# New engine orders for an adaLN transformer layer, with the SBUF-to-SBUF scatters issued by SyncE and ten loads issued later

**Profile.** How to read it: one execution, slowest core, us unless ns; L and a number is a source line. 1 busy time by engine, 2 the same in 40 slices (tenths; PEclk the granted TensorE clock), 3 DMA queues, 4 the chain that set the end, 5 groups by cost and what they waited for, 6 DMA issues and landing times.

```text
span 243.0 us, 4910 instructions; the slowest of 8 cores (236.0 to 243.0 us)
## 1 busy us (share of the span) xinstructions
PE 200.2 (82%) x1757; PEld 161.4 (66%) x1757; DVE 158.3 (65%) x383; ACT 130.4 (54%) x239; POOL 67.2 (28%) x84
## 2 busy tenths in 40 slices
PE   7379398108988759999599979979999799999995
PEld 2279376106567525887267767659986797899995
DVE  7269296807898946898478867936585544366353
ACT  8852342323777616564478578964485229815240
POOL 2355042270432210433012213405234215504200
PEclk9759857855799965999779999996899689999999
DMA  4976728980041730038200410050004200010101
GB/s 115 307 222 154 163 73 279 283 213 1 3 119 53 192 75 0 4 87 261 53 5 8 106 32 1 15 130 3 3 3 121 60 3 5 3 45 0 47 0 43
DMA packets 16404, 19.96 MB, mean 82 GB/s; under 512 B 1916, under 2 KB 14428, under 8 KB 16092
## 3 DMA queue, kind: packets, MB, share of 16 engines
q1 hardware_dynamic: 10652, 11.89, 17.9%
q10 hardware_dynamic: 5728, 7.76, 11.6%
HBM read 7.57 MB, written 1.05 MB: 35 GB/s over the span
## 4 chain that ended last, share of the span: by engine, by line
PE 54%; DMA 16%; ACT 8%; DVE 7%; issue 6%; SPq 4%; ACTq 3%; POOL 2%; DVEq 0%; POOLq 0%
PE bank L1217 21%; DMA k_st_A<-rot_c_k 9%; PE bank L1435 8%; PE bank L1385 7%; DMA q_st_B<-rot_c_c 4%; SPq L447 4%; PE bank L1318 4%; PE bank L1336 4%; PE bank L1394 3%; PE bank L1262 3%; ACTq L447 2%; DVE mx_A L1003 2%; PE bank L1349 2%; DMA q_st_B<-k_st_A 2%; PE bank L1362 2%
## 5 line engine op out<-in xcount | busy, mean ns | idle before, releaser
L770 ACT ACTIVATE probs<-bank 128x512 f32<-128x512 f32 (+1 forms) x96 | 49.7, 601 | 27.9 <-PE bank L1385 12.6
L1003 DVE TENSOR_REDUCE mx_A<-bank 128x2 f32<-128x512 f32 x64 | 39.5, 683 | 23.1 <-PE bank L1318 23.1
L1318 PE MATMUL bank<-k_st_A,q_st_A 64*128 64x256 f32 x128 | 17.6, 406 | 19.8 <-DMA k_st_A<-rot_c_k 18.3
L1318 PEld LDWEIGHTS bank<-k_st_A,q_st_A 64*128 64x128 f32 x128 | 13.1, 274 | 26.9 <-DMA k_st_A<-rot_c_k 19.3
L798 ACT ACTIVATE h_f<-bank,small_t 128x256 f32<-128x256 f32 x32 | 13.4, 471 | 30.7 <-PE bank L1217 27.1
L1385 PE MATMUL bank<-probs,v_a 128*32 128x256 f32 x256 | 21.4, 462 | 1.1 <-ACT probs L770 1.1
L1217 PE MATMUL bank<-t_hi_C,w_hi 128*128 128x256 f32 x64 | 19.6, 306 | 0.0
L1217 PE MATMUL bank<-t_lo_C,w_hi 128*128 128x256 f32 x64 | 19.0, 297 | 0.0
L1217 PE MATMUL bank<-t_hi_C,w_lo 128*128 128x256 f32 x64 | 18.9, 296 | 0.0
L1435 PE MATMUL bank<-w_hi,h_hi 128*128 128x256 f32 x64 | 18.8, 294 | 0.0
L594 POOL TENSOR_TENSOR w_lo<-stage,w_hi 128x512 fp32r<-128x512 f32 x11 | 14.1, 1293 | 16.8 <-DVE w_hi L895 13.5
(11 more groups left out here) (180 smaller groups left out, 516.9 us busy)
## 6 DMA issues: line engine op xcount, KB each, us to landing
stage<-in_w ACTq DMA_DIRECT2D x2, 1024.0 KB, 10.8
q_st_A<-rot_h_q SPq DMA_DIRECT2D x12, 128.0 KB
q_st_B<-rot_h_c SPq DMA_DIRECT2D x10, 128.0 KB, 2.5
lnw_s<-in_lnw SPq DMA_DIRECT2D x2, 512.0 KB, 9.1
k_st_A<-rot_h_k SPq DMA_DIRECT2D x8, 128.0 KB
k_st_A<-rot_h_k ACTq DMA_DIRECT2D x8, 128.0 KB
out_x<-xr SPq DMA_DIRECT2D x8, 128.0 KB, 1.9
q_st_B<-rot_h_c ACTq DMA_DIRECT2D x6, 128.0 KB, 3.1
```

The source lines that it names most:

```text
L770: s_.activation(probs[0:rows, PROBS[f"{s}{k}"][bt], :], bank(f"{s}shift{k}", bt)[0:rows, :], ACT.Exp, scale=SCALE).then_inc(p_done[s].sem, 1)
L1003: v.reduce_max(mx["A"][:, t, par, pair:pair + 2], bank(f"Ascore{k}", bt).rearrange("p (a n) -> p a n", a=2), AX.X).then_inc(mx_done["A"].s ...
L1318: last = mm(o[par][:, j * L:(j + 1) * L], q_st[f"A{bt % 2}"][r, 2 * c + j, t * P:(t + 1) * P], k_st[bt % 2][r, 2 * c + j, :], start=True, ...
```

**Starting point.**

- median of 3 runs: 245.63 us
- the profiled execution's own time: 244.77 us
- its span (slowest core; all cores 236.0 to 243.0): 243.0 us
- PE (TensorE matmul) busy: 200.2 us, 82%
- DVE (VectorE) busy: 158.3 us, 65%
- ACT (ScalarE) busy: 130.4 us, 54%
- POOL (GpSimd) busy: 67.2 us, 28%
- DMA: 19.96 MB; queue shares 17.9% and 11.6%
- the chain that ended last: PE 54%, DMA 16%, ACT 8%, DVE 7%, issue 6%, SyncE's queue 4%, ScalarE's queue 3%

**Reference program.**

```python
xn = _adaln(x, noise_emb, ln1_w, ln1_b)
q, k, v = jnp.split(xn @ qkv_w.T, 3, axis=-1)      # q, k through _rope, per head
x = x + _attn(q, k, v) @ sa_out_w.T                # layer A
xn = _adaln(x, noise_emb, ln2_w, ln2_b)
q = _rope(xn @ q_w.T); k = _rope(context @ k_w.T); v = context @ v_w.T
x = x + _attn(q, k, v) @ ca_out_w.T                # layer B
xn = _adaln(x, noise_emb, ln3_w, ln3_b)
h = jax.nn.gelu(xn @ ffn_w1.T + ffn_b1, approximate=False)
x = x + (h @ ffn_w2.T + ffn_b2)                    # layer C
```

**Patch.** The lists of all five engines are written in a new order, with new PSUM banks and probability slots to match (not shown). The mathematics, the tiles and the sizes of the DMAs stay as they are. All scatters move into SyncE's list, those of the context keys ahead of batch 1. Ten loads are now on ScalarE, in two groups: input 2, wsa, norm weight 1 and wcq behind a wait for the landed scatters of batch 0, and input 3, wca, norm weight 2, the bias, w1 and w2 behind a wait for the landed row maxima of batch 0. PE projects k ahead of q, and transposes batch 1 ahead of the context's values. Some of the splitting moves between VectorE, ScalarE and GpSimd (`context_high`, `context_keys_low`, `values_self`, `outputs`, `zero_keys`, the table of weight splits).

```diff
 HIGHS = {
-    "act": (("k", 0), ("v", 0), ("ck", 0), ("cv", 0), ("cq", 0), ("sa", 0), ("w1", 1), ("w1", 3), ("w1", 2),
-             ("w2", 0), ("w2", 2),),
-    "dve": (("q", 0), ("w2", 1), ("ca", 0), ("w2", 3), ("w1", 0),),
+    "act": (("k", 0), ("ck", 0), ("sa", 0), ("w2", 2), ("w2", 0), ("w2", 1),),
+    "dve": (("q", 0), ("v", 0), ("cv", 0), ("cq", 0), ("ca", 0), ("w1", 3), ("w1", 0), ("w1", 2), ("w2", 3),
+             ("w1", 1),),
 }
...
             load_input(0); load_small(); load_norm_weight(0); load_weight("q"); load_weight("k"); load_rope()
             load_weight("v"); load_context(); load_weight("ck"); load_weight("cv"); load_input(1)
-            load_norm_weight(1); load_weight("sa"); clear_rows(0, "A"); ones_rows(0); clear_rows(0, "B")
-            ones_rows(1); clear_rows(1, "A"); ones_rows(2); stack_queries_high(0, "A", "q", 1)
-            stack_queries_low(0, "A", "q", 0); stack_keys_high(0, 0); stack_keys_low(0, 0)
-            stack_queries_high(1, "A", "q", 1); stack_queries_low(1, "A", "q", 1); stack_keys_high(1, 0)
-            stack_keys_low(1, 0); max_rows(0, "A"); stack_context_keys(0, 0); clear_rows(2, "A")
-            stack_context_keys(0, 1); max_rows(1, "A"); stack_context_keys(1, 1)
-            stack_queries_high(2, "A", "q", 1); stack_queries_high(2, "A", "q", 0); stack_keys_high(2, 1)
...
+            clear_rows(0, "B"); clear_rows(0, "A"); clear_rows(1, "A"); ones_rows(0); ones_rows(1); ones_rows(2)
+            stack_keys_high(0, 1); stack_keys_high(0, 0); stack_keys_low(0, 0); stack_queries_high(0, "A", "q", 0)
+            stack_queries_low(0, "A", "q", 0); stack_keys_low(0, 1); stack_queries_low(0, "A", "q", 1)
+            stack_queries_high(0, "A", "q", 1); stack_context_keys(0, 0); stack_context_keys(1, 0)
+            stack_context_keys(1, 1); stack_context_keys(0, 1); stack_keys_high(1, 0); stack_keys_high(1, 1)
+            stack_queries_high(1, "A", "q", 1); stack_queries_low(1, "A", "q", 0)
+            stack_queries_low(1, "A", "q", 1); stack_keys_low(1, 1); stack_queries_high(1, "A", "q", 0)
+            stack_keys_low(1, 0); max_rows(0, "A"); clear_rows(2, "A"); max_rows(1, "A")
+            stack_queries_high(2, "A", "q", 1); stack_queries_low(2, "A", "q", 1)
...
-            value_columns(); identity(); identity_rounded(); ones_source(); power(0, "A"); weight_low("q", 0)
-            context_low(); weight_low("ck", 0); rotated_low(0, "q"); weight_low("cv", 0); power(1, "A")
...
+            identity(); ones_source(); value_columns(); identity_rounded(); zero_context_keys(0); power(0, "A")
+            weight_low("k", 0); weight_low("ck", 0); context_low(); power(1, "A"); rotated_low(0, "k")
+            split_low(1, "A"); context_keys_low(); weight_low("sa", 0); rotated_low(1, "k"); rotated_low(1, "q")
...
-            def hold_loads(name):
-                act.wait_ge(ld_weight[name], 16)
+            def hold_loads(signal, value):
+                act.wait_ge(signal, value)
...
-            zero_queries("A0"); zero_context_keys(1); zero_queries("B"); zero_queries("A1"); zero_keys(1)
-            norm_product_copy(0); modulate(0, "A"); weight_high("k", 0); weight_high("v", 0); context_high()
-            weight_high("ck", 0); weight_high("cv", 0); rotated_high(0, "q"); stack_queries_high(0, "A", "q", 0)
-            rotated_high(0, "k"); stack_keys_high(0, 1); stack_queries_low(0, "A", "q", 1); stack_keys_low(0, 1)
-            values_cross(0); values_cross(1); values_cross(2); normalise(1, "A"); values_cross(3); hold_loads("sa")
-            load_weight("cq"); modulate(1, "A"); split_high(1, "A"); load_norm_weight(2); load_input(2)
-            weight_high("cq", 0); load_weight("ca"); load_weight("w1"); load_bias(); load_weight("w2")
-            norm_product_copy(1); load_input(3); weight_high("sa", 0); rotated_high(1, "q")
-            stack_queries_high(1, "A", "q", 0); rotated_high(1, "k"); stack_keys_high(1, 1)
-            stack_queries_low(1, "A", "q", 0); stack_keys_low(1, 1); norm_product_copy(2); weight_high("w1", 1)
-            weight_high("w1", 3); max_copy(0, "A"); weight_high("w1", 2); weight_high("w2", 0)
...
+            zero_queries("A1"); zero_queries("B"); zero_keys(1); zero_keys(0); normalise(0, "A")
+            norm_product_copy(0); weight_high("k", 0); modulate(0, "A"); split_high(0, "A"); weight_high("ck", 0)
+            rotated_high(0, "k"); values_self(0); rotated_high(0, "q"); modulate(1, "A"); split_high(1, "A")
+            for k in range(4):
+                values_cross(k)
+            hold_loads(*stacked["A"].at(0)); load_input(2); load_weight("sa"); load_norm_weight(1)
+            load_weight("cq"); weight_high("sa", 0); rotated_high(1, "k"); rotated_high(1, "q")
+            norm_product_copy(1); max_copy(0, "A"); hold_loads(*m_rows["A"].at(0)); load_input(3)
+            load_weight("ca"); exps(0, "A", 0); load_norm_weight(2); load_bias(); load_weight("w1")
+            for k in range(1, 6):
                 exps(0, "A", k)
-            outputs(0, "A", 0)
-            for k in range(10, 16):
+            load_weight("w2")
...
-            zero_keys(0); zero_context_keys(0); statistics(0, "A"); variance(0, "A"); gain_offset()
-            normalise(0, "A"); weight_high("q", 0); gamma_beta(0); split_high(0, "A"); split_low(0, "A")
-            weight_low("k", 0); weight_low("v", 0); rotate(0, "q"); rotate(0, "k"); statistics(1, "A")
-            values_self(0); variance(1, "A"); rotated_low(0, "k"); rotate_context_keys()
...
+            zero_queries("A0"); statistics(0, "A"); variance(0, "A"); gain_offset(); zero_context_keys(1)
+            weight_high("q", 0); weight_low("q", 0); gamma_beta(0); weight_high("v", 0); split_low(0, "A")
+            weight_low("v", 0); context_high(); statistics(1, "A"); rotate(0, "k"); variance(1, "A")
+            rotate(0, "q"); normalise(1, "A"); rotated_low(0, "q"); weight_high("cv", 0); weight_low("cv", 0)
+            rotate_context_keys(); context_keys_high()
+            for k in range(4):
                 maxima_self(0, k)
-            rotate(1, "q"); rotate(1, "k")
-            for k in range(10, 16):
+            rotate(1, "k"); rotate(1, "q")
+            for k in range(4, 16):
                 maxima_self(0, k)
-            negate(0, "A"); weight_low("w1", 1); gamma_beta(1); gamma_beta(2)
-            for k in range(8):
+            negate(0, "A"); statistics(2, "A"); weight_high("cq", 0); gamma_beta(1)
+            for k in range(5):
                 maxima_self(1, k)
-            weight_high("w2", 1); weight_high("ca", 0); statistics(2, "A")
-            for k in range(8, 12):
+            variance(2, "A")
+            for k in range(5, 12):
                 maxima_self(1, k)
...
-            norm_product(0); norm_transpose(0, "A"); norm_product_turn(0); project(0, "q"); project(0, "k")
-            project_values(0); project_context_keys(0); project_context_keys(1); norm_product(1)
+            norm_product(0); norm_transpose(0, "A"); norm_product_turn(0); project(0, "k"); project(0, "q")
+            project_values(0); project_context_keys(0); project_context_keys(1); norm_transpose(1, "A")
             for k in range(4):
                 project_context_values(k)
-            scores_self(0, 0); scores_self(0, 1); norm_transpose(1, "A")
-            for k in range(2, 6):
-                scores_self(0, k)
-            project(1, "q"); scores_self(0, 6); project(1, "k"); norm_product(2); norm_product_turn(1)
-            scores_self(0, 7); norm_product_turn(2); max_transpose(0, "A")
+            scores_self(0, 0); scores_self(0, 1); scores_self(0, 2); project(1, "k"); project(1, "q")
+            scores_self(0, 3); scores_self(0, 4); norm_product(1); scores_self(0, 5); scores_self(0, 6)
+            scores_self(0, 7); norm_product_turn(1); max_transpose(0, "A"); scores_self(1, 0); scores_self(1, 1)
+            scores_self(1, 2); shifted_self(0, 0); shifted_self(0, 1); scores_self(1, 3); scores_self(1, 4)
+            scores_self(1, 5); shifted_self(0, 2); shifted_self(0, 3); weighted(0, "A", 0); norm_product(2)
+            shifted_self(0, 4); shifted_self(0, 5); weighted(0, "A", 1); shifted_self(0, 6); shifted_self(0, 7)
+            norm_product_turn(2); weighted(0, "A", 2); scores_self(1, 6); scores_self(1, 7); norm_transpose(2, "A")
...
+            hidden(0, 3); feed_forward_out(0, 0); max_transpose(2, "B"); output_product(1, "B"); project(3, "c")
+            shifted_cross(2, 0); shifted_cross(2, 1); feed_forward_out(0, 1); weighted(2, "B", 0)
...
```

More of the change, by code:

```diff
@@ L134 @@
[L134 to L151, removed]
+    "AlnT": (1, 0, 5, 4),
@@ new lines @@
+    "AmT": (6, 2, 4, 7),
+    "AoT": (6, 5, 0, 6),
+    "Aon0": (3, 5, 3, 0),
+    "Aon1": (1, 7, 6, 7),
+    "Aout": (0, 6, 2, 2),
+    "Apv0": (5, 1, 6, 5),
+    "Apv1": (4, 3, 0, 2),
+    "Ascore0": (4, 5, 1, 2),
+    "Ascore1": (0, 7, 5, 4),
+    "Ascore2": (2, 1, 7, 5),
+    "Ascore3": (6, 4, 2, 3),
+    "Ascore4": (7, 3, 0, 2),
```

(197 more changed lines are left out.)

257 lines of the change are left out of this document (74 added, 183 removed).

**Predicted.** TensorE was taken to bound most of the span, except the front, where it waits for batch 1's scatters. Terms 4.6 + 3 - 3 + 1 + 2 = 7.6 us took 245.6 to 238.0 us, 8 in 10 between 231.0 and 245.0 us.

**Outcome.** Run time went down by 4.0%.

The changed kernel takes 235.31 us (median of 4 runs, 234.81 to 237.01) against 245.59 us before: ratio 0.9599, 95% interval 0.9528 to 0.9671, so 10.3 us faster. Run again on another chip it took 235.21 us against 242.92 us, ratio 0.9696 (0.9611 to 0.9782), 7.7 us. The profiled execution took 237.01 us, with a span of 235.2 us on its slowest core (all cores 225.4 to 235.2 us).

A forecast was written before the change was run, and what follows sets the result against it.

The forecast's parts named there:

- The hop of batch 1's scatters shrinks by 4.6 us: Between 40 and 60 us, PE's wait for batch 1's scatters: 8.94 us to about 4.3 us, 4.6 us off the path.
- The strongest slow case of the prediction: Held loads come late, VectorE and ScalarE stand still for them, and serial SyncE delays each batch by 3.5 us: 249 us.
- Projecting batch 1 earlier gives 3 us: Ahead of batch 1's hop, earlier transposing and projecting takes part of the stretch off the path: 3 us, an estimate.
- SyncE alone costs 3 us: At batches 0 and 1, SyncE alone issues twelve scatters at 0.578 us each, giving back about 3 us.
- The clock gives 1 us: In the starved front stretch, the low granted clock should rise a little earlier: 1 us.
- One hop of 2.11 us of layer B is covered, 2 us: In later layers, a projection or output product between row maxima and shifted scores covers one 2.11 us hop: 2 us.

The follow-up runs named there:

- the new front with the old tail: Every list of the changed kernel up to about 133 us, then every list of the kernel before: 243.51 us, against 242.63 us for the kernel before.

**Why the prediction was right, and where its terms were not.**

The forecast was 238.0 us, 7.6 us under the kernel before; measured were 235.3 us (10.3 us) and, on a second chip, 7.7 us. The direction, the range and about the size were right. That 7.6 lies so close to 7.7 is in part luck. The sum put most of the gain into the first 60 us and 2 us into the later layers, and the traces have it the other way round.

The main cause of the measured gain is that TensorE's list now has work of its own at the two points in layer B where the scatters of a batch's queries land late. TensorE waited there for 1.45 to 1.70 us (batch 2) and 1.84 to 2.12 us (batch 3) before; in the changed kernel the first wait is gone and the second is 0.64 to 1.01 us. Of 8.4 us between the traces' ends, 5.4 us arise behind 156 us, and 5.0 of them in the two stretches with these waits. With only the lists behind 133 us new, the kernel took 238.16 us against 242.63 us. With only the lists ahead of it new it took 243.51 us (one execution of ten 238.69 us). And with a single call, the first hidden product of batch 1, put back behind the cross scores of batch 3, the changed kernel went from 235.21 to 239.98 us. That run shows the cause for batch 3; for batch 2 it is read from the traces alone.

Point by point:

- *The hop of batch 1's scatters shrinks by 4.6 us because w1 and w2 are held back.* From the issue of the last of these scatters to the first scores it now takes 2.3 us instead of 9.1 us (medians over the cores), so it shrank by 6.8 us, more than forecast, and the scores start 7.8 us earlier (55.3 to 47.5 us). With the second group of loads (input 3, wca, norm weight 2, the bias, w1 and w2) issued early again, the scores start at 58.1 us and the time is 242.4 us, the old one: within the new lists the hold is worth some 7 us. Yet it is a condition for the gain rather than its size. The lead does not last: the shifted scores of batch 1 start at 76.1 us, after the old 73.9 us. What stands in between is VectorE, which on the slowest core waits 4.5 us for w1, now issued at 51.9 us. The strongest slow case of the prediction named this wait; it is real and did not eat the whole gain. With VectorE's six roundings of w1 and w2 moved behind the row maxima of batch 1 the kernel took 237.1 us, and there they delayed batch 2, so what the wait costs by itself stays open.
- *Projecting batch 1 earlier gives 3 us.* The first scatter of batch 1 is issued 2.8 us earlier (40.8 to 38.0 us), so this size was right at its place; it is part of the 7.8 us above and went the same way. Both terms together left 2 to 3 us at 156 us.
- *SyncE alone costs 3 us.* The delay was right, its price was not. The last scatter of batch 0 is issued 3.5 us later (24.4 to 27.9 us), but from there to the first scores it takes 2.4 us instead of 5.3 us, so those start only 0.6 us later (29.6 to 30.2 us). At batch 1 the twelve issues take 1.5 us longer from the first to the last. No run put the second queue back, so this is the price as the traces show it, with the other changes in. In the old kernel the second queue's first scatter of the last batch was issued at 184.50 us, the moment SyncE's was, because both waited for the same clearing copy; two queues saved only issues of about 0.6 us each. The Trainium skill says so in "DMA: Bandwidth & Descriptors", section "Issuing engines are not separate DMA queues": initiating on several engines at once saves only the sequencer's time to initiate, which it calls usually small beside the DMA itself. The trace agrees in kind, though 0.6 us per issue, six to twelve in a row, is not small beside a landing of 2.3 us.
- *The clock gives 1 us.* The cores' mean granted clock rose from a median of 0.882 and 0.889 on the two dies to 0.897 and 0.900. Where one call was moved, the clock is the larger part of the price: between 175 and 205 us TensorE was at half speed for 6.8 us instead of 0.9 us (mean over the cores), which is 3.0 us of full-speed time, behind a wait for the queries only 1.4 us longer. The prediction counted waits and treated the clock as a small extra.
- *One hop of 2.11 us of layer B is covered, 2 us.* This is the step that failed, by size and by reading. The row is the copy that clears rows of the query stack, not the row maxima; the six scatters of the next batch follow it. The chain of the kernel before (core 4) has the same hop again for the last batch:

```profile
182.31 2.17 DMA q_st_B<-k_st_A
...
186.06 3.72 DMA q_st_B<-rot_c_c
189.82 3.63 PE bank L1336 x24
```

The path from the last shifted score to the next cross score was 7.5 us (182.3 to 189.8 us), not 2. TensorE waited 2.1 us of it, so it had about 5.4 us of work in it before, and it ran at half clock for some 7 us on every core. The new list adds the hidden product, about 2.6 us, and the wait is 0.6 to 1.0 us. The hop ahead of it, for batch 2, lost its wait of about 1.7 us altogether. The two stretches together gave 5.0 us, where the prediction had 2.

On the clock, the cores' records know two levels only, 0.5 and 1, 1.2 and 2.4 GHz; the stretches at 0.5 that cost here went with waits of TensorE of 1.8 to 2.7 us inside otherwise full work, on all 24 cores of the three traces that have such waits at batch 3 (the kernel before, the new front with the old tail, the moved call). A wait of 1.45 to 1.70 us at batch 2 was followed by half speed on three of eight cores in the kernel before and on six of eight with the new front and the old tail. The Trainium skill, "TensorE: Matmul & The Clock Gate", section "What's actually happening", states the same two levels; the trace agrees.

Open: by the mean of the cores' spans the halves of the change give 0.6 and 4.8 us and the whole 7.9 us. A front that is ahead seems to help only a tail that can use it; with one execution of the front alone at 238.69 us that is not shown, and it is not explained.

**What to carry to other kernels.**

Read a late DMA hop as a whole, from the event that frees the buffer through the clearing copy and the last scatter to the first consumer, and count the work that TensorE's list holds in between. If it falls 2 us short, add 2 to 3 us of independent work there: here one moved call of 2.6 us was worth 4 to 5 us, since the clock halved at the wait. Bulk loads that nobody needs soon should be held until urgent scatters have landed, but a lead won early should be checked at two or three later points before it is booked, because the next full engine may give it back. A second issuing queue is worth at most its issue time: here its loss delayed the last scatter of batch 0 by 3.5 us and the scores behind it by 0.6 us.

**What the runs showed of the hardware that I had not expected.**

- A wait of 2.06 us instead of 0.71 us (core 1) came with a granted clock of 0.72 instead of 0.91 over the 18 us around it, and the 32 products right behind it took 2.88 us instead of 1.98 us.
- Twelve scatters issued one behind the other on one queue, instead of on two, went out 3.5 us later at batch 0, but the wait from the last issue to the scores fell from 5.3 to 2.4 us (medians over the cores).
- Six loads, about 3 MB, under way beside the scatters stretched the last scatter's landing to 10.00 us, and one scatter's issue on SyncE to 2.56 us, where an undisturbed one takes about 0.6 us: bulk traffic holds up the engine that issues, not only the data.
- The cores of the changed kernel spread early. In its first profiled execution they start the scores of batch 2 between 83.2 and 90.8 us, where the kernel before has 87.1 to 89.4 us, and end between 225.4 and 235.2 us (before: 236.0 to 243.0 us). The held loads of w1 and w2 land at 63.8 and 66.2 us on its slowest core; whether they spread the cores was not tried.
